# Two heads' scores in the row halves of the array, and probabilities divided in place on Pool

### What does this kernel compute?

```python
ctx = layernorm(ctx_1024); latents = layernorm(layernorm(x))
q = latents @ Wq                                   # 112 x 512
k, v = split(concat([ctx, latents]) @ Wkv)         # 487 keys, 512 each
q, k = l2norm(q) * q_scale, l2norm(k) * k_scale    # per head of 64
attn = softmax(mask(q @ k.T * 8))                  # 8 heads of 112 x 487
x = x + tanh(g_xattn) * layernorm((attn @ v) @ Wo)
# experts: each takes its 448 best tokens by sigmoid(x @ Wg)
hid = gelu(ex @ W1 + b1); out = (hid @ W2 + b2) * gate
x = x + tanh(g_ffn) * scatter(out)
```

### What was edited?

- Scores: two heads at a time. q and k keep a high and a low part with all 128 rows in place (two heads of 64 rows), without second copies in the other half. For a pair of heads TensorE runs three products for each, with 64 rows each, one head in the upper and the other in the lower row half of the array (`tile_position`), into two banks.
- Probabilities: the masked scores, the exponentials and the divided probabilities are all in `prob`, which has four buffers. VectorE takes the reciprocals for two heads at a time, and Pool multiplies each head's 112 x 488 probabilities by them in place (`scale_p`); the transposes wait for that. The spreading of the reciprocals on TensorE and the multiplication of the output on VectorE are gone; the output is split from its bank.
- P times V is run in two sections of four heads, where it was four of two; `pT` has a buffer for each head.
- The last normalisation ahead of the gate goes from VectorE to Pool. The order of the steps on TensorE, VectorE, ScalarE and Pool is a new one. Of TensorE's order: heads 6 and 7 are now transposed, and the second section of P times V is run, in the next slot.

The diff, without the lists of the steps except Pool's:

```diff
         qT = sb("qT", [P, 2, 2, KI, S], F32R)
-        qT_low = sb("qT_low", [P, 2, 2, KI, S], F32R)
         V = sb("V", [P, 2, KT, INNER])
         nm = sb("nm", [S, 2, KP])
-        negs = sb("negs", [S, 2, KP])
         least = sb("least", [S, H])
-        prob = sb("prob", [S, 2, KP])
+        prob = sb("prob", [S, 4, KP])
         den = sb("den", [S, 2, H])
         rden = sb("rden", [S, H])
-        pT = sb("pT", [P, 4, KT, S])
-        rden_rows = sb("rden_rows", [P, KI, S])
-        on = sb("on", [P, KI, S])
+        pT = sb("pT", [P, H, KT, S])
...
+                def scale_p(k, h):
+
+                    b, _, _ = slot.at(k)
+                    wait_for(pool, rden_done, H // 2 * b + h // 2 + 1)
+                    settle(pool)
+                    nc.gpsimd.tensor_scalar(prob[:, h % 4, :], prob[:, h % 4, :], rden[:, h:h + 1], None, ALU.mult).then_inc(scaled, 1)
+
+                def gate_norm():
+
+                    b, par, n = slot.at(-2)
+                    wait_for(pool, g_rstd, b + 1)
+                    wait_for(pool, x2_out[par], 16 * (n + 1))
+                    settle(pool)
+                    nc.gpsimd.tensor_scalar(x2[:, par, :], x1[:, par, :], mv_g[:, 0:1], rstd_g[:, :],
+                                            ALU.subtract, ALU.mult).then_inc(x2_done, 1)
...
+                if slot.tail:
+                    scale_p(-1, 6)
                 if slot.gate:
                     gate_rstd()
+                if slot.tail:
+                    scale_p(-1, 7)
+                if slot.gate:
+                    gate_norm()
+                if slot.project:
+                    rnorms(0)
+                if slot.heads:
+                    scale_p(0, 0)
                 if slot.norm:
                     norm_rstd()
                 if slot.project:
-                    rnorms(0)
                     rnorms(1)
+                if slot.heads:
+                    scale_p(0, 1)
+                    scale_p(0, 2)
+                if slot.project:
                     rnorms(2)
+                if slot.heads:
+                    scale_p(0, 3)
+                if slot.project:
                     rnorms(3)
+                if slot.heads:
+                    scale_p(0, 4)
+                if slot.project:
                     rnorms(4)
+                if slot.heads:
+                    scale_p(0, 5)
...
             def empty_k(slot, t):
                 b, par, _ = slot.at(1)
                 wait_for(act, t_full[t_bank_of(f"kT{t}")], t_number(slot, f"kT{t}"))
-                for side, rows in enumerate(SIDES):
-                    last = nc.scalar.activation(kT[rows, par, side, :, t * KR:(t + 1) * KR],
-                                                pieces(KI, KR)(bankT[t_bank_of(f"kT{t}")])[rows], ACT.Copy)
-                last.then_inc(t_high, 1)
+                nc.scalar.activation(kT[:, par, 0, :, t * KR:(t + 1) * KR],
+                                     pieces(KI, KR)(bankT[t_bank_of(f"kT{t}")]), ACT.Copy).then_inc(t_high, 1)
 
             def empty_q(slot):
                 b, par, _ = slot.at(1)
                 wait_for(act, qk_done, 1)
                 wait_for(act, t_full[t_bank_of("qT")], t_number(slot, "qT"))
-                for side, rows in enumerate(SIDES):
-                    last = nc.scalar.activation(qT[rows, par, side, :, :], pieces(KI, S)(bankT[t_bank_of("qT")])[rows],
-                                                ACT.Copy, scale=qk_scale[rows, 0:1])
-                last.then_inc(t_high, 1)
-
-            def repeat_q(slot):
-
-                b, par, _ = slot.at(1)
-                wait_for(act, t_high, high_number(slot, "qT"))
-                for side, rows in enumerate(SIDES):
-                    last = nc.scalar.activation(qT[SIDES[1 - side], par, side, :, :],
-                                                qT[rows, par, side, :, :].bitcast(F32), ACT.Copy)
-                last.then_inc(q_twice, 1)
+                nc.scalar.activation(qT[:, par, 0, :, :], pieces(KI, S)(bankT[t_bank_of("qT")]),
+                                     ACT.Copy, scale=qk_scale[:, 0:1]).then_inc(t_high, 1)
...
             def exp(slot, h):
                 b, par, _ = slot.at(0)
                 wait_for(act, neg_done, H * b + h + 1)
-
-                wait_for(act, p_full, H * b + h - 1)
                 if h == 0:
 
-                    wait_for(act, rden_done, b - 1)
-                nc.scalar.activation(prob[:, h % 2, :], negs[:, h % 2, :], ACT.Exp, bias=least[:, h:h + 1],
+                    wait_for(act, rden_done, H // 2 * (b - 1))
+                nc.scalar.activation(prob[:, h % 4, :], prob[:, h % 4, :], ACT.Exp, bias=least[:, h:h + 1],
                                      scale=-1.0, accum_out=den[:, par, h:h + 1]).then_inc(exp_done, 1)
...
-            def empty_rden(slot):
+            def high_o(slot):
 
                 b, _, _ = slot.at(-1)
-                wait_for(act, on_done, b)
-                empty_t(slot, "oT", rden_rows[:, :, :], pieces(KI, S))
-
-            def high_o(slot):
-
-                b, _, _ = slot.at(-1)
-                wait_for(act, on_done, b + 1)
+                wait_for(act, pv_done, H * (b + 1))
                 wait_for(act, wo_full, b)
-                nc.scalar.activation(oT[:, 0, :, :], on[:, :, :], ACT.Copy).then_inc(o_high, 1)
+                nc.scalar.activation(oT[:, 0, :, :], pieces(KI, S)(bankO), ACT.Copy).then_inc(o_high, 1)
...
-                wait_for(dve, exp_done, H * b + h - 1)
+                wait_for(dve, p_full, H * b + h - 3)
                 settle(dve)
-                nc.vector.tensor_tensor_reduce(negs[:, h % 2, :], bankS[0:S, h % 2, 0:KP], nm[:, par, :], 1.0, MIN_START,
+                nc.vector.tensor_tensor_reduce(prob[:, h % 4, :], bankS[0:S, h % 2, 0:KP], nm[:, par, :], 1.0, MIN_START,
                                                ALU.add, ALU.min, least[:, h:h + 1]).then_inc(neg_done, 1)
 
-            def divide(slot):
-                b, par, _ = slot.at(-1)
-                wait_for(dve, exp_done, H * (b + 1))
-                wait_for(dve, on_done, b)
-                nc.vector.reciprocal(rden[:, :], den[:, par, :]).then_inc(rden_done, 1)
-
-            def normalise(slot):
-                b, _, _ = slot.at(-1)
-                bank = t_bank_of("oT")
-                wait_for(dve, pv_done, H * (b + 1))
-                wait_for(dve, t_free[bank], t_number(slot, "oT"))
-                wait_for(dve, o_low, b)
-                nc.vector.tensor_tensor(on[:, :, :], pieces(KI, S)(bankO), rden_rows[:, :, :], ALU.mult).then_inc(on_done, 1)
+            def divide(slot, k, pair):
+
+                b, par, _ = slot.at(k)
+                wait_for(dve, exp_done, H * b + 2 * pair + 2)
+                wait_for(dve, scaled, H * (b - 1) + 2 * pair + 2)
+                nc.vector.reciprocal(rden[:, 2 * pair:2 * pair + 2], den[:, par, 2 * pair:2 * pair + 2]).then_inc(rden_done, 1)
...
-            def gate_norm(slot):
-                b, par, n = slot.at(-2)
-                wait_for(dve, g_rstd, b + 1)
-
-                wait_for(dve, x2_out[par], 16 * (n + 1))
-                nc.vector.tensor_scalar(x2[:, par, :], x1[:, par, :], mv_g[:, 0:1], rstd_g[:, :],
-                                        ALU.subtract, ALU.mult).then_inc(x2_done, 1)
...
                 wait_for(dve, t_high, high_number(slot, f"kT{t}"))
-                for side, rows in enumerate(SIDES):
-                    last = nc.vector.tensor_tensor(kT[SIDES[1 - side], par, side, :, cols], pieces(KI, KR)(bankT[bank])[rows],
-                                                   kT[rows, par, side, :, cols].bitcast(F32), ALU.subtract)
-                last.then_inc(t_free[bank], 1)
+                nc.vector.tensor_tensor(kT[:, par, 1, :, cols], pieces(KI, KR)(bankT[bank]),
+                                        kT[:, par, 0, :, cols].bitcast(F32), ALU.subtract).then_inc(t_free[bank], 1)
 
             def low_q(slot):
                 b, par, _ = slot.at(1)
                 bank = t_bank_of("qT")
                 wait_for(dve, t_high, high_number(slot, "qT"))
-                for side, rows in enumerate(SIDES):
-                    last = nc.vector.scalar_tensor_tensor(
-                        out=qT_low[rows, par, side, :, :], in0=pieces(KI, S)(bankT[bank])[rows], scalar=qk_scale[rows, 0:1],
-                        in1=qT[rows, par, side, :, :].bitcast(F32), op0=ALU.mult, op1=ALU.subtract)
-                last.then_inc(t_free[bank], 1)
+                nc.vector.scalar_tensor_tensor(
+                    out=qT[:, par, 1, :, :], in0=pieces(KI, S)(bankT[bank]), scalar=qk_scale[:, 0:1],
+                    in1=qT[:, par, 0, :, :].bitcast(F32), op0=ALU.mult, op1=ALU.subtract).then_inc(t_free[bank], 1)
 
             def low_o(slot):
                 b, _, _ = slot.at(-1)
                 wait_for(dve, o_high, b + 1)
                 wait_for(dve, wo_full, b)
```

(232 more changed lines are left out.)

4 lines of the change are left out of this document (removed).

### What did one profiled run look like?

One profiled execution on the slowest core, in us unless ns is written; L12 is line 12 of the kernel. 1 busy time (PEld: TensorE's weight loads), 2 busy tenths in 40 slices (PEclk: granted clock), 3 DMA queues, 4 the chain that ended last, 5 costly groups with the idle time before them and its releaser, 6 DMA issues.

```text
span 766.5 us, 16665 instructions
## 1 busy us (share of the span) xinstructions
PE 680.5 (89%) x5079; PEld 583.8 (76%) x5079; DVE 639.3 (83%) x1625; ACT 497.2 (65%) x1003; POOL 346.0 (45%) x382
## 2 busy tenths in 40 slices
PE   0689999999999999999999999951199999999993
PEld 0467888888888888888888888741089999999992
DVE  7679999989999999999999997747759888888761
ACT  1468889888898888898898898941014433334420
POOL 1325355546546546556446545311022565444533
PEclk9979999999999999999999999995569999999997
DMA  7301022101101101101100000005001565544422
GB/s 200 98 0 34 28 83 73 46 14 32 44 12 32 44 12 32 44 12 32 39 12 11 18 2 18 19 14 170 0 26 50 134 159 147 147 120 115 104 25 24
DMA packets 29591, 42.61 MB, mean 56 GB/s; under 512 B 3456, under 2 KB 23744, under 8 KB 29440
## 3 DMA queue, kind: packets, MB, share of 16 engines
q1 hardware_dynamic: 23920, 34.78, 14.8%
q0 software_dynamic: 5632, 7.34, 5.9%
HBM read 34.78 MB, written 7.34 MB: 55 GB/s over the span
## 4 chain that ended last, share of the span: by engine, by line
PE 82%; DVE 7%; issue 3%; SPq 2%; ACT 2%; DMA 1%; POOL 1%; DVEq 0%; POOLq 0%; ACTq 0%
PE bankK L407 20%; PE bankV L407 19%; PE bankS L407 10%; PE bankO L1552 7%; PE bankP L1537 7%; PE bankS L1528 4%; PE bankS L1530 3%; PE bankT L1504 3%; DVE hit L1263 2%; PE bankT L1563 2%; PE bankT L1462 1%; DMA b_rows<-in_L_ffn_b_dram 1%; PE bankO L1700 1%; PE bankT L1513 1%; PE bankT L1594 1%
## 5 line engine op out<-in xcount | busy, mean ns | idle before, releaser
L517 POOL TENSOR_TENSOR rnorm<-ss_max,minus_half 122x8 f32<-122x8 f32 (+1 forms) x80 | 135.8, 1697 | 6.7
L407 PE MATMUL bankK<-even 128*122 128x512 f32 x384 | 103.6, 406 | 8.2 <-DVE even L1094 5.8
L407 PE MATMUL bankV<-even 128*122 128x512 f32 x384 | 106.5, 413 | 0.1
L734 ACT ACTIVATE prob<-negs,least 112x488 f32<-112x488 f32 x128 | 89.7, 703 | 25.4 <-DVE least L1026 24.9
L892 ACT ACTIVATE hid<-bankS,b1T 128x448 f32<-128x448 f32 x64 | 40.7, 635 | 97.7 <-PE bankS L407 97.7
L1026 DVE CUSTOM_DVE_ANT_0 negs<-bankS,nm 112x488 f32<-112x488 f32 x128 | 84.1, 658 | 14.3 <-PE bankS L1530 9.2
L407 PEld LDWEIGHTS bankK<-even 128*122 128x122 f32 x384 | 70.2, 187 | 28.8 <-DVE even L1094 6.2
L588 POOL DMA_INDIRECT ex<-tokens_scratch,idx x32 | 42.4, 1324 | 107.0 <-issue 79.0
L1106 DVE TENSOR_TENSOR kT<-bankT,kT 64x488 fp32r<-64x488 f32 x128 | 85.0, 664 | 3.9 <-ACT kT L704 0.7
L407 PEld LDWEIGHTS bankV<-even 128*122 128x122 f32 x384 | 68.8, 189 | 15.4 <-DVE y_o L1055 0.3
L741 ACT ACTIVATE pT<-bankP 122x448 f32<-122x448 f32 x128 | 69.7, 544 | 10.4 <-PE bankP L1537 9.1
(11 more groups left out here) (224 smaller groups left out, 1522.6 us busy)
## 6 DMA issues: line engine op xcount, KB each, us to landing
raw<-in_L_ffn_W_dram SPq DMA_DIRECT2D x16, 1024.0 KB, 5.7
ctx_in<-in_ctx_dram SPq DMA_DIRECT2D x16, 375.0 KB
x_in<-in_x_dram SPq DMA_DIRECT2D x16, 112.0 KB
x_res<-in_x_dram SPq DMA_DIRECT2D x16, 112.0 KB, 2.2
out_dram<-x SPq DMA_DIRECT2D x16, 112.0 KB, 1.9
tokens_scratch<-x SPq DMA_DIRECT2D x16, 112.0 KB, 1.9
raw<-in_L_xattn_Wkv_dram SPq DMA_DIRECT2D x1, 1024.0 KB, 10.7
b_all<-in_L_ffn_b_dram SPq DMA_DIRECT2D x1, 896.0 KB, 5.2
```

The source lines that it names most:

```text
L407: mm = nc.tensor.matmul(out, lhs(a), rhs(b), start=first and n == 0, stop=last and n == 2)
L517: nc.gpsimd.tensor_tensor(rnorm[0:rows, m, :], ss_max[0:rows, m, :], minus_half[0:rows, 0:H], ALU.pow).then_inc(rn_done, 1)
L734: nc.scalar.activation(prob[:, h % 2, :], negs[:, h % 2, :], ACT.Exp, bias=least[:, h:h + 1], scale=-1.0, accum_out=den[:, par, h:h + 1]). ...
```

### What were the times without the change?

| | before |
|---|---|
| median of 3 runs (lowest, highest) | 765.84 us (764.77, 767.94) |
| profiled execution: its own time; span | 768.66 us; 766.5 us |
| busy: TensorE, weight loads | 680.5 us (89%), 583.8 us (76%) |
| busy: VectorE, ScalarE, Pool | 639.3 us (83%), 497.2 us (65%), 346.0 us (45%) |
| chain that ended last: TensorE, VectorE | 82%, 7% of the span |

### What happened to the run time?

New time over old: 1.081, so slower.

The changed kernel took 829.08 us (median of 4 runs, 827.49 to 830.00), against 766.89 us for the kernel before in the same comparison: 1.081 times as long, 95% interval 1.077 to 1.085.

What follows compares the result with a forecast made beforehand. TensorE was taken to bound the kernel; sparing it 2.2 us per batch, 35 us over sixteen batches, less 9 us for waits and later last batches, gave 740 us, range 727 to 757 us.

Steps and rivals of the forecast that it cites:

- TensorE bounds the kernel: Through the sixteen batches TensorE was taken as the limit, busy 437.02 of 440 us; VectorE and ScalarE savings only slack.
- What TensorE is spared: TensorE, per batch: 0.87 us from dropped spreading of reciprocals, 1.35 us from paired scores; 2.2 us together, 35 us over sixteen.
- the last batches would end later: End of the kernel: with little else to run, the last batches finish later; part of the 9 us taken off.
- A scaling of 488 elements takes 0.8 to 1.0 us on Pool: Pool's one-input scaling, estimated from 0.74 us for 256 two-input elements; Pool comes to some 23 of a 27 us batch.
- Some 9 us are lost to waits and at the end: Longer path from exponential to transpose: TensorE waits now and then, last batches end later; 9 us taken off the gain.
- The strongest way to a slower kernel is Pool: Pool's scaling at 1.41 us: 27 us work plus 1.9 us waits, batch some 30 us, 780 us; slower, chance 0.09.
- If the two halves merely took turns: Paired scores on TensorE: six passes of 0.22 us cost a pair 0.3 us more, time near 768 us; no own chance.

### Why was the prediction wrong?

The main cause of the 62 us: Pool's eight scalings of the probabilities take 1.71 us each on average, 13.7 us per batch, and with them Pool's list fills a batch, so that TensorE waits for what comes late from it. A batch went from 29.2 to 32.2 us, on average over twelve. With the scaling cut to 8 of 488 columns, nothing else changed, the kernel took 759.2 us; with the whole scaling on ScalarE, at 0.71 us each, 762.6 us; and with eight operations of the same size, whose results nobody uses, added to Pool's list in the kernel before, without any other part of the change, 812.7 us.

Not all of the loss lies in the steady batches. The spans of the two profiled executions differ by 60.6 us. Of these, 36.0 us lie in the twelve batches from the first to the thirteenth start of Pool's gate step (the step before the gate's reciprocal root, once per batch), 11.2 us ahead of them, 11.9 us in the last three batches and 1.5 us behind. The unused operations in the kernel before added 34.0 us to the twelve batches, but only 2.4 us ahead of them and 3.7 us in the last three. With the scaling cut to 8 columns the stretch ahead was 3.2 us shorter than in the kernel before and the last three batches 3.3 us longer. So at the two ends too the length of the scalings makes most of the loss; that it does so there because the transposes wait for them fits, but no run tried it alone.

What VectorE lost beside Pool's scalings is a part of all this that was not separated: its normalised keys took 0.81 us on average instead of 0.68 us, and the second step of the context's normalisation 0.57 instead of 0.48 us, together about 0.8 us per batch.

**TensorE bounds the kernel.** Right of the kernel before, where it was busy for 437 of 440 us. It did not stay so: after the change it was busy for 394 of the 440 us.

**What TensorE is spared: 0.87 us per batch because the reciprocals are no longer spread, 1.35 us because the scores of two heads share the array, 2.2 us together.** The mechanism was right, the size was not. The two heads do overlap in the row halves: six passes in turn would have taken 6 x 0.22 = 1.3 us, and a pair took 0.85 us, but not the expected 0.7 us. The eight lone heads took 4.0 us per batch by the starts in the timeline, four pairs take 3.4 us: 0.6 us saved. Some other groups took longer in the new order; six products of the values, for one, 1.52 instead of 1.46 us. With Pool's scaling out of the way, and TensorE busy throughout, a batch was 28.3 us: 0.9 us shorter than before, not 2.2 us. Over sixteen batches this would be 14.7 us; the run with the scaling on ScalarE ended 4.4 us ahead of the kernel before. Its thirteenth gate step started 15.2 us earlier than before (445.59 against 460.81 us), its last one 7.3 us earlier (511.15 against 518.44 us): half of the gain was lost in the last three batches. That the last batches would end later was forecast.

**A scaling of 488 elements takes 0.8 to 1.0 us on Pool.** This is the step that failed, and it decided the outcome. By the two-input operation (256 elements in 0.74 us) it would be 1.41 us; the estimate took six or seven tenths of that because the scaling has one input, and no row showed that one input is cheaper per element. Measured: 0.32 us for 8 columns, 1.23 us for 366 and 1.52 us for 488, undisturbed, so about 2.5 ns per element, and up to 2.05 us beside some operations of VectorE. The normalisation ahead of the gate took 1.22 us on Pool, where it had taken 0.38 us on VectorE. Pool came to 29 us of a 32.2 us batch (396.4 of 440 us), not to 23 of 27. The Trainium skill's GPSIMD Engine Reference, section 3.1, has 769 ns for 512 elements as the best case of Pool's loop; here 488 took 1.52 us, and the measurement decides.

**Some 9 us are lost to waits and at the end.** That TensorE would wait behind the scalings was named rightly, the size was not. TensorE's three waits in a batch come to 3.1 us (1.32 behind a scaling, 0.57 and 1.18 behind the norms of keys and queries), by themselves about 49 us over sixteen batches.

**The strongest way to a slower kernel is Pool.** This was the right mechanism, at a chance of 0.09, priced at 780 us with 1.41 us per scaling. Its own terms, 27 us of work and 1.9 us of waits, make 28.9 us with the one wait per batch that its rows show, less than the 29.1 us of a batch before, so they don't lead to the batch of 30 us from which the 780 us came. The price left out two things: a scaling is 1.71 us, and Pool need not be full to cost time. Pool's list and TensorE's are in fixed orders and feed each other, so each has waits that the other ends. With a quarter of the columns left out each scaling was 0.28 us shorter and a batch 1.2 us, as if four of the eight scalings lay on the loop. With the normalisation of 1.22 us taken off Pool the kernel gained only 5.2 us, and Pool waited 1.0 us for VectorE's reciprocals instead. Which four it is was read from the chain of waits and not tried one by one.

**If the two halves merely took turns, the time would stay near 768 us.** They did not take turns. By the prediction's own terms, though, this case adds 0.2 to 0.3 us per batch after the 0.87 us saved, some 4 us, so 770 us before any waits.

### What carries over to other kernels?

Work that is moved to an idle engine is priced by that engine's own rows at the same shape, and where there is none, by the dearest near row, not by a guess of what fewer inputs save; even that row was low here, with 1.41 us against 1.52 us undisturbed. Add the moved work to the whole list of that engine in a batch: at 29 us of 32 it was no longer spare here, because its short steps, the roots that the norms need, stood behind the long ones. And a microsecond taken off such an engine is worth something only where the chain of waits passes through it: 1.22 us per batch off Pool gave 5.2 us over the whole run.

### What did the runs show of the hardware?

Pool's one-input multiplication by a column, 112 x 488, takes 1.52 us, ScalarE's 0.71 us. In the changed kernel 78 of the 128 scalings took 1.50 to 1.53 us and the other 50 took 1.92 to 2.05 us, all of these beside operations of VectorE with two inputs from SBUF (`kn`, `qn`, `z`). Either side can give way. A scaling that started 0.05 us ahead of `kn` took 2.04 us, and `kn` 0.69 us; one that started 0.20 us ahead took 1.52 us, and `kn` 1.01 us. With a constant factor, a scaling that started 0.06 us ahead kept 1.44 us, and `kn` took 1.08 us. The Trainium skill's GPSIMD Engine Reference, section 1, says that Pool shares its SBUF interfaces with VectorE, with contention for VectorE's instructions with two SBUF inputs. The trace agrees, with these numbers; which of the two gave way changed with the distance of their starts and with the factor's form.

Two matmul streams in the two row halves, 64 rows and 488 columns each, three passes each, took 0.85 us, against estimates of 0.66 us in full overlap (3 x 0.22 us, the spacing of such passes in the kernel before) and 1.32 us in turn.
